# Four transformer blocks: another order of the setup, and the gated attention added on GpSimd

## The edit

- The loads of x for the groups behind the first two move from ScalarE's queue to SyncE's, behind the staging loads; the other weights of layer 0 are loaded later than its main ones, on a semaphore of their own.
- TensorE computes half of layer 1's shifts and scales ahead of group 0, and the rest of the modulation at other points of bodies -3 and -2. The banks and one room of the modulation change with it.
- VectorE runs more_ones (memsets, 7 instructions) at its start instead of in body -3, and the splits of layers 1 to 3 and keep_mods at other points of bodies -2 and -1.
- keep_gates on ScalarE and copy_mods of the later layers on TensorE move from the start of body 0 into body -1.
- add_attention, 64 adds of 128x288, moves from VectorE to GpSimd.

Not shown below: the new semaphore's name in the list, and more_ones, whose instructions stay as they are.

```diff
@@ -288,7 +288,8 @@
         gate_rows = flat[0:SEQS, 0:LAYERS * 2 * DIM].rearrange("b (l n) -> b l n", l=LAYERS)
-        w_ada_rem = [norm_room[0:REM + 1, l * 6 * DIM:(l + 1) * 6 * DIM] for l in range(LAYERS - 1)]
+        w_ada_rem = [norm_room[0:REM + 1, l * 6 * DIM:(l + 1) * 6 * DIM] for l in range(2)]
+        w_ada_rem.append(gates[:, :, :, :].rearrange("p w b n -> p (w b n)")[0:REM + 1, 0:6 * DIM])
         w_ada_rem.append(flat[0:REM + 1, LAYERS * 2 * DIM:(LAYERS * 2 + 6) * DIM])
@@ -307,7 +308,7 @@
-        shift_banks = [score_bank[0][:, 0:256], st_bank[0][:, 0:256], st_bank[0][:, 256:512], st_bank[1][:, 0:256]]
+        shift_banks = [score_bank[0][:, 0:256], st_bank[0][:, 0:256], st_bank[1][:, 0:256], st_bank[1][:, 256:512]]
         gate_places = {(0, w): score_bank[1][0:SEQS, w * DIM:(w + 1) * DIM] for w in range(2)}
@@ -398,9 +399,16 @@
+            def load_x(i):
+                at = sum(X_LOADS[:i])
+                n = X_LOADS[i]
+                eng.dma_start(x[:, at:at + n, :], t["x"][at:at + n].rearrange("b t d -> t b d")).then_inc(setup[f"x{i}"], 16)
+            def load_main(l):
+                eng.dma_start(w_h[l][:, :], t[f"h_w{l}"][0:128, :]).then_inc(setup["weights" if l else "weights_first"], 16)
             def load_weights(l):
-                done = setup["weights" if l else "weights_first"]
-                eng.dma_start(w_h[l][:, :], t[f"h_w{l}"][0:128, :]).then_inc(done, 16)
+                done = setup["weights" if l else "weights_late"]
                 eng.dma_start(w_o[l][:, :], t[f"o_w{l}"][0:128, :]).then_inc(done, 16)
@@ -416,11 +424,12 @@
             load_ada(1)
+            load_main(0)
+            eng.wait_ge(setup["stage_clear"], 1 + LAYERS + 1)
             load_ada(2)
-            load_weights(0)
+            load_stage(1)
             load_ada(3)
-            eng.wait_ge(setup["stage_clear"], 1 + LAYERS + 1)
-            load_stage(1)
+            load_x(2)
             load_stage(2)
@@ -437,8 +446,11 @@
+            load_weights(0)
             store_gates(0, 1, 1)
+            load_x(3)
             for l in range(1, LAYERS):
+                load_main(l)
                 load_weights(l)
@@ -672,6 +684,14 @@
+            def add_attention(g, h):
+                if not ok(g):
+                    return
+                need(eng, "proj_gated", g, h)
+                need(eng, "n1_ready", g, GB - 1)
+                eng.tensor_tensor(pair_of(g, h), pair_of(g, h), gated[0][:, h, :], ALU.add).then_inc(S["x_attn"], 1)
@@ -703,6 +723,7 @@
                     rstd_of(M, 0)
+                add_attention(P, 1)
                 add_mlp(Q, 0)
@@ -711,6 +732,7 @@
                     low(M, 0)
+                add_attention(g, 0)
@@ -723,12 +745,11 @@
-            at = 0
-            for i, n in enumerate(X_LOADS):
-                eng.dma_start(x[:, at:at + n, :], t["x"][at:at + n].rearrange("b t d -> t b d")).then_inc(setup[f"x{i}"], 16)
-                if at == 0:
+            for i in range(2):
+                at = i * GB
+                eng.dma_start(x[:, at:at + GB, :], t["x"][at:at + GB].rearrange("b t d -> t b d")).then_inc(setup[f"x{i}"], 16)
+                if i == 0:
                     eng.dma_start(part_of[:, :], t["part_of"]).then_inc(setup["part_of"], 16)
-                at += n
@@ -899,7 +920,6 @@
                     eng.wait_ge(setup["masks"], MASKS)
-                if g == 0:
                     keep_gates()
@@ -1240,13 +1259,6 @@
-            def add_attention(g, h):
-                if not ok(g):
-                    return
-                need(eng, "proj_gated", g, h)
-                eng.tensor_tensor(pair_of(g, h), pair_of(g, h), gated[0][:, h, :], ALU.add).then_inc(S["x_attn"], 1)
@@ -1278,7 +1290,8 @@
-                eng.wait_ge(setup["mods_done"], MODS * l + 1)
+                eng.wait_ge(setup["mods_done"], MODS * max(l, 3 if l > 1 else 0) + 1)
                 for main, n, bank in ((mod_main, 128, shift_banks[l][:, 0:128]),
@@ -1301,13 +1314,8 @@
-                if g == -2:
-                    split_mid(1)
                 if ok(L):
                     mid_or_raw(L, 1)
-                if g == -2:
-                    split_low(1)
-                    keep_mods(1)
                 if normed_heads(J) and late:
@@ -1328,30 +1336,28 @@
                     keep_mods(0)
+                if g == -2:
+                    split_high(1)
+                    split_mid(1)
                 if g == -1:
                     split_high(2)
-                    split_mid(2)
                 if late:
...
                 residual(P, 1, 0)
-                add_attention(P, 1)
                 if g == -1:
+                    split_mid(2)
                     split_low(2)
-                    split_high(3)
-                    split_mid(3)
                 maxima_of(J, 0)
...
                     keep_copied(0, 1, 0)
-                    split_high(1)
-                    more_ones()
                 order(J, 1)
                 residual(Q, 0, 1)
-                if g == -1:
-                    split_low(3)
+                if g == -2:
+                    split_low(1)
                 if late:
@@ -1362,6 +1368,10 @@
                 maxima_of(J, 2)
+                if g == -2:
+                    keep_mods(1)
+                if g == -1:
+                    split_high(3)
                 divide(g, 1)
@@ -1369,6 +1379,10 @@
                 maxima_of(J, 3)
+                if g == -1:
+                    split_mid(3)
+                    keep_mods(2)
+                    keep_mods(3)
@@ -1390,13 +1404,11 @@
                 divide(g, 2)
-                add_attention(g, 0)
                 maxima_of(J, 4)
...
                 if g == -1:
-                    keep_mods(2)
-                    keep_mods(3)
+                    split_low(3)
                     keep_copied(1, LAYERS, 1)
@@ -1448,8 +1460,7 @@
             gates_of(0)
-            shifts_of(1, range(4))
-            gates_of(1)
+            shifts_of(1, range(2))
             copy_mods(0, 1, 0, 2)
@@ -1658,8 +1669,6 @@
                 queries_keys(L, 1)
-                if g == -2:
-                    shifts_of(3, range(2))
                 flip_rows(Q, 1, 1)
@@ -1671,8 +1680,6 @@
                 queries_keys(L, 2)
-                if g == -2:
-                    shifts_of(3, range(2, 4))
                 flip_o(P, 3)
@@ -1691,6 +1698,8 @@
                     head_norms(L)
+                if g == -2:
+                    shifts_of(2, range(2))
                 project(P, 1)
@@ -1707,9 +1716,9 @@
                 if g == FIRST:
-                    shifts_of(2, range(4))
+                    shifts_of(1, range(2, 4))
                 if g == -2:
-                    gates_of(3)
+                    shifts_of(2, range(2, 4))
                 scores(J, 2)
@@ -1717,6 +1726,8 @@
                     spread_norms(L, 1)
+                if g == -2:
+                    gates_of(2)
@@ -1732,15 +1743,20 @@
                     spread_norms(L, 2)
+                if g == -1:
+                    copy_mods(1, LAYERS, 1, 2 * LAYERS + 1)
                 if g == FIRST:
-                    eng.wait_ge(setup["weights_first"], 16 * 5)
+                    eng.wait_ge(setup["weights_first"], 16)
                     eng.wait_ge(setup["split"], SPLITS)
...
                 if g == FIRST:
-                    gates_of(2)
+                    gates_of(1)
+                if g == -2:
+                    shifts_of(3, range(4))
+                    gates_of(3)
                 project(g, 0)
@@ -1750,8 +1766,8 @@
                 if g == 0:
-                    copy_mods(1, LAYERS, 1, 2 * LAYERS + 1)
                     eng.wait_ge(setup["ones"], ONES)
+                    eng.wait_ge(setup["weights_late"], 16 * 4)
                     eng.wait_ge(setup["weights"], 16 * 5 * (LAYERS - 1))
```

More of the change, by code:

```diff
@@ L323, in blocks_kernel @@
         setup = {name: ctx.enter_context(nc.semaphore("set_" + name)) for name in (
-            "x0", "x1", "x2", "x3", "weights_first", "weights", "stage_clear", "part_of", "staged0", "staged1", "staged2", "staged3", "split", "c", "ada0", "ada1", "ada2", "ada3", "gain", "const", "ones",
+            "x0", "x1", "x2", "x3", "weights_first", "weights_late", "weights", "stage_clear", "part_of", "staged0", "staged1", "staged2", "staged3", "split", "c", "ada0", "ada1", "ada2", "ada3", "gain", "const", "ones",
             "c_exp", "silu", "mods_done", "mods_copied", "mods_kept", "gates_kept", "gates_stored", "picks", "pads", "masks", "mask_on", "out")}
@@ L999, in _ @@
                 eng.memset(buf[:, :], 1.0).then_inc(setup["ones"], 1)
[L1001 to L1010, removed]
+            eng.memset(oT_rem[0:O_ROW, :], 0.0).then_inc(setup["ones"], 1)
+            eng.memset(oT_rem[O_ROW:128, :], 1.0).then_inc(setup["ones"], 1)
+            eng.memset(gelu[64:128, FCT - 1, :], 1.0).then_inc(setup["ones"], 1)
+            eng.memset(table_use[:, :], 0.0).then_inc(setup["ones"], 1)
```

(5 more changed lines are left out.)

## The computation

```python
mod = silu(c) @ ada_w + ada_b                      # [32, 6 * 144]
shift_a, scale_a, gate_a, shift_f, scale_f, gate_f = split(mod, 6)
h = norm(x) * (1 + scale_a) + shift_a
q, k, v = split(h @ qkv_w + qkv_b, 3)              # block 0 normalises q and k per head
o = softmax(q @ k.T / sqrt(9)) @ v
x = x + gate_a * (o @ proj_w + proj_b)
h = norm(x) * (1 + scale_f) + shift_f
x = x + gate_f * (gelu(h @ fc1_w + fc1_b) @ fc2_w + fc2_b)
```

## Where the time went without the edit

| | |
|---|---|
| time, median of 3 runs | 1380.3 us (1373.98 to 1381.52) |
| the profiled execution's own time | 1377.49 us |
| its span | 1375.8 us |
| busy: TensorE (PE) | 1213.0 us, 88% |
| busy: VectorE (DVE) | 1065.6 us, 77% |
| busy: ScalarE (ACT) | 881.2 us, 64% |
| busy: GpSimd (POOL) | 260.8 us, 19% |
| VectorE's adds of the gated attention into x (L1248), 64 | 35.3 us, 552 ns each |
| GpSimd's adds of the gated MLP into x (L680), 64 of the same shape | 53.9 us, 842 ns each |
| VectorE's maxima (L1181), 512 | 328.6 us, 683 ns each |
| chain that ended last | PE 50%, DVE 25%, issue 10%, ACT 7% |

### One profiled run, no edit

One profiled execution on the slowest core, in us unless ns is written; L12 is line 12 of the kernel. 1 busy time (PEld: TensorE's weight loads), 2 busy tenths in 40 slices (PEclk: granted clock), 3 DMA queues, 4 the chain that ended last, 5 costly groups with the idle time before them and its releaser, 6 DMA issues.

```text
span 1375.8 us, 36470 instructions
## 1 busy us (share of the span) xinstructions
PE 1213.0 (88%) x13028; PEld 768.5 (56%) x13060; DVE 1065.6 (77%) x2814; ACT 881.2 (64%) x2122; POOL 260.8 (19%) x382
## 2 busy tenths in 40 slices
PE   6775779999969999999999999999989999998886
PEld 4312345565536666666666666666655665666654
DVE  5467678898868888888888888888878888897632
ACT  1132566676757777777777777777777666766653
POOL 3010011221122222222122221222212222211101
PEclk9999899999989999999999999999999999999998
DMA  6431355433464444444444444444578767667410
GB/s 174 129 96 44 100 125 129 109 87 93 110 174 130 123 130 124 121 124 125 125 124 127 124 124 125 126 125 129 128 151 151 146 142 130 121 129 149 78 27 26
DMA packets 209409, 163.63 MB, mean 119 GB/s; under 512 B 82872, under 2 KB 187264, under 8 KB 209232
## 3 DMA queue, kind: packets, MB, share of 16 engines
q1 hardware_dynamic: 204928, 158.94, 48.2%
q10 hardware_dynamic: 4304, 2.36, 0.6%
HBM read 98.05 MB, written 62.41 MB: 117 GB/s over the span
## 4 chain that ended last, share of the span: by engine, by line
PE 50%; DVE 25%; issue 10%; ACT 7%; SPq 4%; DMA 3%; another core or an unknown queue 0%; DVEq 0%; POOLq 0%; POOL 0%; ACTq 0%
PE lin L1630 10%; DVE maxima L1181 8%; PE lin L1646 7%; PE o_bank L1583 6%; PE score_bank L1476 5%; PE score_bank L1520 3%; PE st_bank L1551 3%; ACT h2T L773 2%; DVE stats L1043 2%; PE lin L1634 2%; PE lin L1616 2%; ACT p_room L787 2%; PE score_bank L1492 2%; DVE gated L1239 2%; PE score_bank L1486 1%
## 5 line engine op out<-in xcount | busy, mean ns | idle before, releaser
L1181 DVE TENSOR_REDUCE maxima<-score_bank 128x4 f32<-128x512 f32 x512 | 328.6, 683 | 61.8 <-PE score_bank L1520 59.2
L787 ACT ACTIVATE p_room<-st_bank 128x512 f32<-128x512 f32 x512 | 276.7, 596 | 108.7 <-PE st_bank L1551 74.8
L689 POOL TENSOR_TENSOR part_low<-qk_rest,part_mid 96x512 bf16<-96x512 f32 x96 | 113.8, 1186 | 403.6 <-DVE part_mid L1164 403.6
L1630 PE MATMUL lin<-h2T,w_h 128*128 128x512 f32 (+1 forms) x320 | 170.1, 630 | 4.4 <-ACT h2T L773 2.6
L1646 PE MATMUL lin<-w_f,gelu 128*128 128x144 f32 (+1 forms) x1280 | 170.0, 288 | 0.8 <-DVE gated L1239 0.8
L1583 PE MATMUL o_bank<-p_room,v_room 128*32 128x128 f32 x4096 | 166.1, 280 | 0.0
L1646 PEld LDWEIGHTS lin<-w_f,gelu 128*128 128x128 f32 (+1 forms) x1280 | 160.5, 190 | 2.8 <-DVE gated L1239 1.6
L1520 PE MATMUL score_bank<-stack_room 62*128 62x128 bf16 x2048 | 103.7, 221 | 56.2 <-DVE maxima L1181 21.5
L893 ACT ACTIVATE gelu<-lin 128x512 f32<-128x512 f32 (+1 forms) x160 | 90.9, 589 | 81.9 <-PE lin L1634 75.5
L1520 PEld LDWEIGHTS score_bank<-stack_room 62*128 62x128 bf16 x2048 | 59.8, 95 | 129.9 <-issue 53.3
L680 POOL TENSOR_TENSOR x<-x,gated 128x288 f32<-128x288 f32 x64 | 53.9, 842 | 403.1 <-DVE gated L1239 403.1
(11 more groups left out here) (176 smaller groups left out, 2182.8 us busy)
## 6 DMA issues: line engine op xcount, KB each, us to landing
stack_room<-stack_dram SPq DMA_DIRECT2D x192, 256.0 KB, 5.8
stack_dram<-part_high SPq DMA_DIRECT2D x64, 288.0 KB, 3.5
gates<-gates_dram SPq DMA_DIRECT2D x64, 288.0 KB, 3.4
norm_room<-stack_dram SPq DMA_DIRECT2D x64, 256.0 KB, 6.1
stack_dram<-part_mid SPq DMA_DIRECT2D x64, 192.0 KB, 2.5
stack_dram<-part_high SPq DMA_DIRECT2D x64, 144.0 KB, 3.3
stack_dram<-part_mid SPq DMA_DIRECT2D x64, 96.0 KB, 3.0
stack_dram<-part_low SPq DMA_DIRECT2D x64, 96.0 KB, 2.1
```

The lines of the kernel that those rows point to most:

```text
L689: eng.tensor_tensor(part_low[:, T, :], qk_rest[:, T, :], part_mid[:, T, :], ALU.subtract)\
L787: eng.activation(probs[:, i % PBUFS, :], st_bank[i % 2][:, :], ACT.Exp, scale=float(HD) ** -0.5)\
L1181: eng.tensor_reduce(maxima[:, b, CH * c:CH * c + CH], bank_of(f"S{i}")[:, :].rearrange("p (h k) -> p h k", h=CH), AX_X, ALU.max)\
L1630: eng.matmul(o, w_h[l][:, cols], h2T[:, :], start=True, stop=False)
```

## Forecast, written ahead of the run

The prediction took TensorE to bound the kernel after the first hundred microseconds. From 1380.3 us it took 10 us for the start and 6 for the moved adds, giving 1364 us, in 8 of 10 cases between 1352 and 1375.

## Timing with the edit

Faster: a run takes 1.7% less time than it did.

The changed kernel takes 1355.62 us (median of 4 runs, 1355.29 to 1358.36); before stood at 1380.91 us in the same comparison. That is 25.3 us less, a ratio of 0.983 with a 95% interval of 0.98 to 0.986. The forecast was 1364 us, within 1352 to 1375.

The account below looks back on a forecast made before the run.

Parts of the forecast that it names:

- The first group's last part is ready near 35 us, 15 to 16 us sooner: Start: with VectorE's layer 1 split and memsets elsewhere and TensorE's modulation halved, the part written at 50.47 us gains 15 to 16.
- 6 to 7 us are given back where the whole modulation of layer 3 stands between two query matmuls: Start, second group: some 8 us of modulation between its first two query matmuls delays the first group's last VectorE split.
- The splits of layers 2 and 3, now on both sides of the first maxima, are worth 1 to 4 us: Start, VectorE: these splits, before all ahead of the first maxima at 107.17 us, now straddle them, gaining 1 to 4 us.
- Net at the start about 10 us: Start of the kernel: its gains and the time given back together make it about 10 us faster.
- I take 6 us in all: Main loop: 64 adds, 35.3 us, leave VectorE, but TensorE idles little and waits for much else; 6 us gained.
- The feared way to slower: GpSimd's 842 ns adds delay statistics or slow VectorE's reads: 0.5 us per group, start gains nothing, 1396 us; slower by over 0.5%: 0.05.

## Afterwards

### Why the prediction was right in direction and too small

The main cause: of the 25.3 us, about 12 come from the setup and about 13 from the loop. In the setup a wait of 10.26 us for layer 1's rows on VectorE no longer stands ahead of the first group. In the loop one VectorE add no longer stands ahead of maxima that TensorE waits for. With both adds back on VectorE and the new setup kept, the kernel took 1368.4 us, 11.8 us below the kernel before. With only one line of the kernel before moved, so that VectorE's add comes behind the maxima, it took 1368.5 us, again 11.8 us below.

- "The first group's last part is ready near 35 us, 15 to 16 us sooner" was right in its mechanism and a little short: it came at 32.45 us, 18.0 sooner. With only VectorE's split and memsets put back it came at 40.19 us and the kernel took 1360.5 us. With only the loads put back it came at 33.19 us and the kernel took 1357.4 us. So VectorE's order did most of it, and the loads' order hardly mattered once that was right. Some 4 us came from TensorE's lighter start: ScalarE began to modulate the first group at 28.57 us instead of 32.89. No run took that part alone.
- "6 to 7 us are given back where the whole modulation of layer 3 stands between two query matmuls" was right in its mechanism and a little short: the second group's first two query tiles were copied 3.29 us apart before and 10.79 after, 7.5 us given back.
- "The splits of layers 2 and 3, now on both sides of the first maxima, are worth 1 to 4 us" fits: the first maxima came 13.2 us sooner, which is 18.0 less 7.5 and 2.7 more. That the splits made these 2.7 us was not tested by itself.
- "Net at the start about 10 us" measured 11.8 us, with both adds back on VectorE and only the setup changed (7 to 14 us by the interval).
- "I take 6 us in all" for the 64 adds that leave VectorE is the term that was sized wrong. It measured 12.8 us, the distance from 1368.4 us with both adds back to 1355.6. The prediction took it from TensorE's total idle time and VectorE's load, and named no wait that the move would shorten. What counts is one place: the first half's add ran on VectorE right ahead of maxima that TensorE's query matmul waited for, 12.4 us in all, 28 times. Putting that single add back cost 10.4 us of the 12.8 (1366.0 us); the second half's add was worth about 2 us, less than the spread of the runs. The wait points at the instruction but does not size it: in layers 1 and 2 it is 0.42 us a group, while each group gained 0.6 us there. That its total, 12.4 us, comes so near to 12.8 is in part luck. The add itself took 0.77 us there, as it ran into a subtraction on GpSimd; the gain lay between the two.
- The feared way to slower, that GpSimd's adds come late or slow VectorE's reads, cost next to nothing. GpSimd's adds took 793 ns, and VectorE sat idle 0.2 us in all ahead of the statistics that read their sums. Five VectorE casts that overlapped one of these adds took 0.39 to 0.41 us instead of 0.17, 1.1 us in all.
- That the adds went to GpSimd was not what gained. With both adds on VectorE and the first one behind the maxima, the kernel took 1354.7 us, level with 1355.6 within the spread of the runs.

VectorE was 77% busy, and with 35.3 us of adds taken from it the kernel was 12.8 us faster. The Trainium skill, page Perfetto Trace Analysis, section Optimization Strategy, asks to look for the gaps on the bounding engine within a regime and for what releases them. This trace agrees: the gap of 0.42 us ahead of a query matmul was released by the maxima, and the instruction to move stood right ahead of them.

### What to carry to other kernels

When an in-order engine gets work taken away, don't price it by its load or by the busy engine's total idle time: look up which wait of the bounding engine ends behind that very instruction, and what the instruction takes on the chain of waits there. In layers 1 and 2 the wait came to 0.42 us a group, the instruction to 0.77, and the gain was 0.6. If the instruction is only in the way, moving it a few places down its own engine's list can be worth as much as moving it to another engine (11.8 us here from one line). In a setup, look for a wait for a late load that stands ahead of work of the first tile: putting the waiting work behind that tile gave more here than loading sooner (with the loads back in their old order 1357.4 us, with the split and the memsets back ahead of the first group 1360.5, changed kernel 1355.6).

### What the hardware showed that was not expected

The granted clock printed for the start of the kernel before is not the clock at which TensorE ran. The stretch from 90 to 130 us is given 1.00 in the kernel before and 0.59 in the changed one. Kernel before, then the changed kernel:

```profile
90.00:130.00 40.00, 22.39 (x74) 7.83 (x72) 33.33 (x65) 11.91 (x24) 4.13 (x6) 1.00 0.31 76
```

```profile
90.00:130.00 40.00, 23.24 (x152) 10.89 (x152) 31.47 (x62) 10.79 (x27) 4.68 (x5) 0.59 0.29 76
```

The durations tell another story. In the kernel before, the same pair of query matmuls takes 1.99 us at 86 us and 1.07 us at 714 us:

```profile
86.20 1.99 PE L1476 MATMUL score_bank<-h1T,w_h 128*96 128x512 f32 x2 [0.87 <-DVE norm_room L1114]
```

At 133.96 us it is still 2.02 us. So TensorE ran at the lower of its two levels, 1.2 GHz, where 1.00 is printed. In the changed kernel the pair takes 2.02 us at 32 and at 76 us, and both kernels start slow. The changed kernel's first 33 us are printed as 1.00 too. Taken by its granted clocks the change would seem to cost clock at the start; by the durations it doesn't. The kernel before was also seen with a mean clock of 0.954 and of 0.977 in runs of 1380.03 and 1379.40 us. The Trainium skill, page TensorE: Matmul & The Clock Gate, section What's actually happening, says that the default state is the throttled one and that activity releases it; the durations agree with that.

VectorE and GpSimd do slow each other in this kernel, where their instructions overlap. In the kernel before, 18 VectorE adds ran into GpSimd's subtraction and took 0.76 to 0.77 us each. Six more overlapped it a little and took 0.54 to 0.55 us, the other 40 took 0.45 to 0.46. In the changed kernel the five casts of maxima that overlapped one of GpSimd's new adds took 0.39 to 0.41 us instead of 0.17. The maxima, which read PSUM and not SBUF, were not slowed: 680 ns in the 110 that overlapped one of the new adds, 685 ns in those that did not. The new adds fell almost only beside these, so the 50.8 us that they ran on GpSimd cost VectorE little. The Trainium skill, page Perfetto Trace Analysis, section Optimizing Scalar/DVE Operations, warns that the two engines share a read port of SBUF, so that offloading between them might not help. The lengthened instructions agree with that, and the run with both adds on VectorE behind the maxima (1354.7 us against 1355.6) shows no gain from the offloading either.
